# Attention over features on eight cores: GpSimd takes the heads' means and sum, and three orders change

## The chip, the cores and the metric

The kernel runs on all 8 cores of one Trainium2 chip. Each core takes 256 of the 2048 samples and works alone; the cores exchange nothing. The metric is the time of one launch on the device, in microseconds, of the slowest core.

## What is computed

A recommendation model: 13 numeric and 26 categorical features a sample become 39 tokens of 64 numbers, three attention layers with two heads run over them, and a dot product with a sigmoid gives one number a sample.

```python
x = concat([num[:, :, None] * W_num + b_num, cat_tables[arange(26), cat]], axis=1)   # (B, 39, 64)
for l in range(3):
    Q, K, V = x @ W_Q[l].T, x @ W_K[l].T, x @ W_V[l].T            # two heads of 32
    attn = softmax(einsum('bqhd,bkhd->bhqk', Q, K) / sqrt(32))
    x = einsum('bhqk,bkhd->bqhd', attn, V) @ W_O[l].T + x @ W_Res[l].T
y = sigmoid(x.reshape(B, -1) @ W_final.T + b_final)
```

## The kernel before

A core's samples are cut into 22 chunks of 12 samples (2 groups of 2 x 3 samples); the last is smaller. The weights are multiplied with one another at the start, so that a layer has one matrix for its scores and one for its values, and the third layer's values are folded with the final weights: `worth` is what each key would add to the output, and only its mean under the softmax is needed.

A chunk passes through a pipeline of steps that is written out by hand, the same for each engine. In step i the chunk `this` is in layer 0 (the first layer), `past1` in layer 1, `past2` in layer 2, `past3` and `past4` in the last sums; `ahead1` to `ahead3` are chunks whose tokens are gathered or turned. What sets the order is thus the program text of each engine, and semaphores between the engines. Each engine runs its own list in order.

- TensorE (lines 518 to 613): `turn` transposes tokens, `project_keys`, `project_values` and `project_worth` multiply by weights, `score` makes the scores into the one PSUM tile `ps_s`, `turn_probs` turns the probabilities, `skip_into` writes the residual product into `ps_y` and `mix_values` adds the attention's output to it. `turn_probs` waits for `r_done`, the completion of `skip_into`, as they share a bank.
- VectorE (lines 835 to 864): for each layer `maxima` (L746), `subtract` (L753), `sums` (L727) and `invert` (L733); for the first two layers `probabilities` (L739). For the end `head_logits` (L767) sums `gain` over the keys into `num_h`, `head_means` (L774) multiplies it by `inv` into `part_h`, and `add_heads` (L779) adds the two heads of `part_h` into `partial`. `skip_logits` (L761) sums the residual's part.
- ScalarE (lines 689 to 716): copies out of PSUM (`take_x`, `take_y`, `take_keys`, `take_values`, `take_worth`, all L631), three masked copies in `spread` (L670) and the exponentials (L679).
- GpSimd (lines 342 to 358): three gathers of table rows a step (L247, L255), the numeric tokens (L278, L288), `multiply_skip` (L297, writes `skip`) and `multiply_worth` (L307, writes `gain`). The first gather of a step waits for the completion of the first layer's values (`val_done[0]`), the last for the third layer's scores.

After the last step TensorE sums `partial` over the rows, waits for nothing but `fin_done` and `skip_summed`, and a short chain makes the sigmoid.

## Time and profile before

| what | us |
|---|---|
| median of 3 runs | 270.93 |
| lowest and highest | 269.55, 272.57 |
| the profiled execution | 269.27 |
| its spans, core by core | 261.4 to 267.4 |
| span of the profiled core (2) | 267.4 |
| TensorE busy | 231.8 (87%) |
| VectorE busy | 210.8 (79%) |
| ScalarE busy | 176.3 (66%) |
| GpSimd busy | 134.9 (50%) |

The profile is of one execution, on its slowest core. In it PE is TensorE's matmuls, PEld its weight loads, DVE is VectorE, ACT is ScalarE and POOL is GpSimd. A row of a timeline gives the start, the time from the first start to the last end of the instructions that it merges, the engine, the line, the operation, the tiles and their shapes; in square brackets stands for how long the engine sat idle before and what ended it. Instructions of VectorE and ScalarE overlap by about 0.1 us, as the next starts while the last drains. The ends of matmuls are modelled.

### The profile page before, as it was taken

How to read it: one execution, taken by the hardware profiler on the slowest of the kernel's cores; microseconds unless marked ns; L12 is line 12 of the kernel's file. 1: busy time of each engine (PE TensorE's matmuls, PEld its weight loads, DVE VectorE, ACT ScalarE, POOL GpSimd, SP SyncE). 2: the span in 40 equal slices, each digit the busy share in tenths (PEclk: the TensorE clock that was granted, in tenths of full speed). 3: DMA queues.
4: the chain of work that ended last, by engine and by line, in shares of the span. 5: the costliest groups of instructions: out<-in, count | busy, mean ns of one | idle time of the engine just before them, and what ended most of it. 6: DMA issues, size and time to landing. Idle time of an engine off the chain costs nothing.

```text
span 267.4 us, 12443 instructions; the slowest of 8 cores (261.4 to 267.4 us)
## 1 busy us (share of the span) xinstructions
PE 231.8 (87%) x5457; PEld 182.4 (68%) x5457; DVE 210.8 (79%) x432; ACT 176.3 (66%) x398; POOL 134.9 (50%) x166
## 2 busy tenths in 40 slices
PE   5785879999999999999999999999999999877431
PEld 5653657787777777777777777778778678656321
DVE  3513456799999999999999999999999988893561
ACT  0024348878778778878868878877877877864320
POOL 4775416459448458458458457467467232022030
PEclk9999999999999999999999999999999999997655
DMA  3010000000000000000000000000000000000000
GB/s 73 16 22 12 4 12 13 13 13 10 10 13 10 10 10 13 12 12 13 10 10 13 10 10 14 10 10 15 11 10 13 6 2 5 2 2 2 0 5 0
DMA packets 3100, 3.06 MB, mean 11 GB/s; under 512 B 1918, under 2 KB 2060, under 8 KB 3046
## 3 DMA queue, kind: packets, MB, share of 16 engines
q0 software_dynamic: 2112, 1.77, 3.6%
q8 instruction: 44, 0.72, 1.2%
q1 hardware_dynamic: 686, 0.28, 0.7%
q10 hardware_dynamic: 248, 0.20, 0.3%
q14 instruction: 10, 0.08, 0.1%
HBM read 2.24 MB, written 0.00 MB: 8 GB/s over the span
## 4 chain that ended last, share of the span: by engine, by line
PE 50%; DVE 37%; ACT 4%; issue 4%; DMA 2%; POOL 0%; DVEq 0%; ACTq 0%
PE ps_ty L456 11%; PE ps_s L437 10%; PE ps_key L391 10%; DVE probs L753 8%; DVE partial L779 8%; DVE top L746 8%; PE ps_ty L425 7%; PE ps_val L402 5%; DVE probs L739 4%; DVE den L727 4%; ACT mix L670 3%; DVE inv L733 2%; PE ps_ty L447 2%; PE ps_x L378 2%; DVE partial_skip L761 1%
## 5 line engine op out<-in xcount | busy, mean ns | idle before, releaser
L670 ACT ACTIVATE mix<-ps_ty,same 117x312 f32<-117x312 f32 (+1 forms) x132 | 58.5, 516 | 26.8 <-PE ps_ty L425 26.8
L247 POOL DMA_INDIRECT tok_main<-in_tables,row_main x44 | 52.4, 1191 | 43.5 <-PE ps_val L402 33.8
L391 PE MATMUL ps_key<-x,key_w 64*64 64x234 f32 (+1 forms) x528 | 67.8, 368 | 0.9 <-ACT x L631 0.9
L746 DVE TENSOR_REDUCE top<-ps_s 103x12 f32<-103x468 f32 (+1 forms) x66 | 42.1, 638 | 20.9 <-PE ps_s L437 19.1
L631 ACT ACTIVATE keys<-ps_key 128x468 f32<-128x468 f32 (+1 forms) x66 | 37.4, 567 | 26.9 <-PE ps_key L391 26.9
L727 DVE TENSOR_REDUCE den<-probs 103x12 f32<-103x468 f32 (+1 forms) x66 | 41.8, 633 | 12.9 <-ACT probs L679 9.2
L456 PE MATMUL ps_ty<-mix,vals 117*64 117x117 f32 x688 | 45.8, 274 | 4.8 <-ACT mix L670 4.5
L425 PEld LDWEIGHTS ps_ty<-ident,probs 39*64 39x64 f32 (+1 forms) x1376 | 31.4, 132 | 23.0 <-issue 22.2
L391 PEld LDWEIGHTS ps_key<-x,key_w 64*64 64x64 f32 x528 | 42.6, 139 | 6.3 <-issue 1.4
L456 PEld LDWEIGHTS ps_ty<-mix,vals 117*64 117x64 f32 x688 | 36.1, 138 | 15.6 <-issue 14.5
L425 PE MATMUL ps_ty<-ident,probs 39*64 39x39 f32 (+1 forms) x1376 | 35.4, 224 | 12.8 <-DVE probs L739 10.8
L437 PE MATMUL ps_s<-keys,x 64*39 64x78 f32 x1548 | 43.0, 236 | 2.4 <-issue 2.3
L753 DVE TENSOR_TENSOR probs<-ps_s,top 103x468 f32<-103x468 f32 (+1 forms) x66 | 42.6, 645 | 2.3
L679 ACT ACTIVATE probs<-probs 103x468 f32<-103x468 f32 (+1 forms) x66 | 39.1, 593 | 5.4 <-DVE probs L753 5.3
L255 POOL DMA_INDIRECT tok_rest<-in_tables,row_rest x22 | 22.0, 998 | 37.4 <-PE ps_val L402 34.4
L437 PEld LDWEIGHTS ps_s<-keys,x 64*39 64x39 f32 x1548 | 32.0, 115 | 10.9 <-issue 8.1
L402 PE MATMUL ps_val<-val_w,x 64*53 64x128 f32 (+1 forms) x688 | 33.2, 284 | 0.3 <-issue 0.3
L297 POOL TENSOR_TENSOR skip<-x,skip_w 128x234 f32<-128x234 f32 (+1 forms) x22 | 14.6, 663 | 33.7 <-ACT x L631 33.2
L739 DVE TENSOR_TENSOR probs<-probs,inv 103x468 f32<-103x468 f32 (+1 forms) x44 | 28.4, 645 | 1.5
L307 POOL TENSOR_TENSOR gain<-probs,worth 103x468 f32<-103x468 f32 (+1 forms) x22 | 25.9, 1180 | 3.2 <-ACT probs L679 3.2
L447 PE MATMUL ps_ty<-x,res_w 64*64 64x234 f32 (+1 forms) x176 | 27.2, 367 | 0.0
L631 ACT ACTIVATE vals<-ps_val 117x512 f32<-117x512 f32 (+1 forms) x44 | 25.9, 588 | 0.0
(86 smaller groups left out, 233.7 us busy)
## 6 DMA issues: line engine op xcount, KB each, us to landing
tok_main<-in_tables,row_main POOLq DMA_INDIRECT x44
tok_rest<-in_tables,row_rest POOLq DMA_INDIRECT x22
key_in<-in_w_key ACTq DMA_DIRECT2D x1, 144.0 KB, 2.8
val_in<-in_w_val SPq DMA_DIRECT2D x1, 144.0 KB, 4.0
res_w<-in_wres_t SPq DMA_DIRECT2D x2, 32.0 KB
num_in<-in_num ACTq DMA_DIRECT2D x1, 52.4 KB
fin_in<-in_w_fin SPq DMA_DIRECT2D x1, 41.8 KB
cat_sb<-in_cat SPq DMA_DIRECT2D x1, 27.1 KB
```

What stands on the lines that cost most here:

```text
L247: pool.indirect_dma_start(out=tok_main[:, c, t, :], out_offset=None, in_=tab_rows, in_offset=bass.IndirectOffsetOnAxis(ap=row_main[:, c, t ...
L391: last = nc.tensor.matmul(ps_key[half, h * G * TOK:h * G * TOK + groups_in(c) * TOK], key_w[half, n, h, :], tokens_of(n, c)[half], start=T ...
L402: last = nc.tensor.matmul(ps_val[first:end, t, g * H * E:(g + 1) * H * E], x[n][half, c % 2, g, first:end], val_w[half, n, :, :].rearrange ...
L425: last = nc.tensor.matmul(ps_ty[first:end, g, k:k + F], probs[n][0][rows, t, h, :, :].rearrange("p j k -> p (j k)")[:, first:end], ident[r ...
L437: last = nc.tensor.matmul(to[:, :, j, :], x[n][half, c % 2, g, j * F:(j + 1) * F], keys[n][half, g, j, :, :], start=True, stop=True, skip_ ...
L456: last = nc.tensor.matmul(ps_y[E * t:E * (t + 1), g * TOK:(g + 1) * TOK], vals[n][:, t, g, h, :], mix[n][:, t * H + h, :, g, :], start=Fal ...
L631: return nc.scalar.activation(to, of, ACT.Copy)
L670: last = nc.scalar.activation(mix[n][:, :, j, 0:groups_in(c), :].rearrange("p n g q -> p g n q"), ps_ty[0:TOK, 0:groups_in(c), TURNED:TURN ...
L679: nc.scalar.activation(probs_of(n, c)[0:rows], probs_of(n, c)[0:rows], ACT.Exp, scale=SCALE).then_inc(exp_ready[n], 1)
L727: nc.vector.tensor_reduce(den[n][0:rows].rearrange("p t h j -> p (t h j)"), probs_of(n, c)[0:rows].rearrange("p t h j k -> p (t h j) k"), ...
L746: nc.vector.tensor_reduce(top[n][0:rows].rearrange("p t h j -> p t (h j)"), ps_s[0:rows, :, 0:J * H * F].rearrange("p t (r k) -> p t r k", ...
L753: nc.vector.tensor_tensor(probs_of(n, c)[0:rows].rearrange("p t h j k -> p t (h j) k"), ps_s[0:rows, :, 0:J * H * F].rearrange("p t (r k) ...
```

## The change

GpSimd takes `head_means` and `add_heads` from VectorE, around its second gather; VectorE sums the gain at the very start of a step. Because the small tiles are now shared between engines, `invert` of the last layer and `head_logits` wait for `part_done`, and `head_means` waits for `fin_done`. On GpSimd a step's first gather waits for the first layer's scores instead of its values. On TensorE the second layer's residual product moves ahead of the first layer's scores, and the second layer's keys ahead of the first layer's values. On ScalarE the second layer's output is copied ahead of the next chunk's tokens.

```diff
+                def head_means(c):
+                    rows = rows_in(c)
+                    pool.wait_ge(inv_ready[last_l], c + 1)
+                    pool.wait_ge(num_done, c + 1)
+                    if c:
+                        pool.wait_ge(fin_done, c)
+                    nc.gpsimd.tensor_tensor(part_h[0:rows], num_h[0:rows], inv[last_l][0:rows], ALU.mult).then_inc(part_done, 1)
+
+                def add_heads(c):
+                    rows = rows_in(c)
+                    pool.wait_ge(part_done, c + 1)
+                    nc.gpsimd.tensor_tensor(partial[0:rows, :, c, :], part_h[0:rows, :, 0, :], part_h[0:rows, :, 1, :],
+                                            ALU.add).then_inc(fin_done, 1)
...
                     if this is not None:
-                        pool.wait_ge(val_done[0], this + 1)
+                        pool.wait_ge(s_done[0], this + 1)
                     gather_next(i, 0)
                     if ahead2:
                         multiply_numbers(ahead2)
                         add_bias(ahead2)
+                    if past4 is not None:
+                        head_means(past4)
                     gather_next(i, 1)
+                    if past4 is not None:
+                        add_heads(past4)
...
                 def invert(n, c):
                     rows = rows_in(c)
                     dve.wait_ge(den_ready[n], c + 1)
+                    if n == last_l and c:
+                        dve.wait_ge(part_done, c)
...
                     dve.wait_ge(gain_ready, c + 1)
+                    if c:
+                        dve.wait_ge(part_done, c)
...
+                    if past4 is not None:
+                        head_logits(past4)
                     if this is not None:
                         maxima(0, this)
                         subtract(0, this)
-                    if past4 is not None:
-                        head_logits(past4)
                     if past3 is not None:
                         sums(2, past3)
-                    if past4 is not None:
-                        head_means(past4)
...
-                    if past4 is not None:
-                        add_heads(past4)
```

TensorE, from one step into the next, before: the first matmul of each group with its waits. L413 is `project_worth`, L437 `score` of the first layer, L447 `skip_into` and L425 `turn_probs` of the second layer, L402 `project_values` of the first layer, L391 `project_keys` of the second layer and L378 `turn`.

```order
L413 MATMUL ps_val<-x,out_w 39x117 [waits val_ready1,out_kept]
...
L437 MATMUL ps_s<-keys,x 39x2x39 [waits sub_ready2,key_ready0,x_ready0]
...
L447 MATMUL ps_ty<-x,res_w 64x234 [waits x_ready1]
...
L425 MATMUL ps_ty<-ident,probs 64x39 [waits r_done1,p_ready1,mix_ready0]
...
L402 MATMUL ps_val<-val_w,x 64x128 [waits val_ready2]
...
L391 MATMUL ps_key<-x,key_w 64x234 [waits x_ready1,key_ready0]
...
L378 MATMUL ps_x<-ident,tok_main 128x2x52 [waits num_ready,x_ready0,rest_in1,main_in2]
```

The same place of the change, where the lines stand 18 further down.

```order
L431 MATMUL ps_val<-x,out_w 39x117 [waits val_ready1,out_kept]
...
L465 MATMUL ps_ty<-x,res_w 64x234 [waits x_ready1]
...
L455 MATMUL ps_s<-keys,x 39x2x39 [waits sub_ready2,key_ready0,x_ready0]
...
L443 MATMUL ps_ty<-ident,probs 64x39 [waits r_done1,p_ready1,mix_ready0]
...
L409 MATMUL ps_key<-x,key_w 64x234 [waits x_ready1,key_ready0]
...
L420 MATMUL ps_val<-val_w,x 64x128 [waits val_ready2]
...
L396 MATMUL ps_x<-ident,tok_main 128x2x52 [waits num_ready,x_ready0,rest_in1,main_in2]
```

The residual product went from directly ahead of the turning, which waits for its `r_done1`, to ahead of the scores, with its wait for `x_ready1` (ScalarE's copy of the first layer's output) in front of them. The keys and the values changed places.

GpSimd, one step before, from the first gather on (L255 and L247 are gathers, L278 and L288 the numeric tokens).

```order
L255 DMA tok_rest<-in_tables,row_rest 104x64 [waits x_turned,val_done0]
L278 TENSOR_TENSOR tok_mul<-num_in 78x128 [waits num_ready]
L288 TENSOR_TENSOR tok_num<-tok_mul,num_in 78x128 [waits x_turned,mul_done]
L247 DMA tok_main<-in_tables,row_main 104x64 [waits x_turned]
L297 TENSOR_TENSOR skip<-x,skip_w 128x234 [waits skip_summed,x_ready2]
L307 TENSOR_TENSOR gain<-probs_1,worth 103x468 [waits num_done,exp_ready2,val_ready2]
L247 DMA tok_main<-in_tables,row_main 104x64 [waits x_turned,s_done2]
```

The same of the change.

```order
L255 DMA tok_rest<-in_tables,row_rest 104x64 [waits x_turned,s_done0]
L278 TENSOR_TENSOR tok_mul<-num_in 78x128 [waits num_ready]
L288 TENSOR_TENSOR tok_num<-tok_mul,num_in 78x128 [waits x_turned,mul_done]
L317 TENSOR_TENSOR part_h<-num_h,inv 103x12 [waits fin_done,num_done,inv_ready2]
L247 DMA tok_main<-in_tables,row_main 104x64 [waits x_turned]
L322 TENSOR_TENSOR partial<-part_h 103x2x3 [waits part_done]
L297 TENSOR_TENSOR skip<-x,skip_w 128x234 [waits skip_summed,x_ready2]
L307 TENSOR_TENSOR gain<-probs_1,worth 103x468 [waits num_done,exp_ready2,val_ready2]
L247 DMA tok_main<-in_tables,row_main 104x64 [waits x_turned,s_done2]
```

The two products stand on either side of the second gather, and the first gather has another semaphore to wait for.

## Rows read from the trace of the kernel before

**Rows 1.** Busy us by stretch: PE, PEld, DVE, ACT, POOL, clock, DMA share, GB/s

```profile
150.70:160.80 10.10, 9.72 (x260) 7.68 (x254) 9.49 (x19) 8.01 (x19) 6.12 (x7) 1.00 0.06 11
```

**Rows 2.** Timeline of TensorE, steady steps: start, us, engine, line, operation, tiles, shapes

```profile
159.90 0.62 PE L425 MATMUL ps_ty<-ident,probs 39*64 39x39 f32 x31 [0.38 <-DVE probs L739]
...
210.46 0.45 PE L425 MATMUL ps_ty<-ident,probs 39*64 39x39 f32 x18 [0.43 <-DVE probs L739]
```

**Rows 3.** Timeline of TensorE, the last step with no past4

```profile
49.13 0.62 PE L425 MATMUL ps_ty<-ident,probs 39*64 39x39 f32 x31
...
52.88 0.61 PE L447 MATMUL ps_ty<-x,res_w 64*64 64x234 f32 x4
53.30 0.75 PE L391 MATMUL ps_key<-x,key_w 64*64 64x234 f32 x5
...
57.71 0.59 PE L437 MATMUL ps_s<-keys,x 64*39 64x78 f32 x24
58.11 0.57 PE L447 MATMUL ps_ty<-x,res_w 64*64 64x234 f32 x4
58.84 0.38 PE L425 MATMUL ps_ty<-ident,probs 39*64 39x39 f32 x12
```

**Rows 4.** Timeline of VectorE in a steady step

```profile
163.41 0.65 DVE L739 TENSOR_TENSOR probs<-probs,inv 103x468 f32<-103x468 f32 x1
...
165.41 1.39 DVE L779 TENSOR_TENSOR partial<-part_h 103x6 f32<-103x6 f32 x1
166.72 0.22 DVE L733 RECIPROCAL inv<-den 103x12 f32<-103x12 f32 x1
```

**Rows 5.** Instructions on the tile partial: ns min/median/max, first and last start

```profile
L779 DVE TENSOR_TENSOR partial<-part_h x22: 147/1398/1432, 64.3 to 260.6; 103x6 f32<-103x6 f32 x21, 39x6 f32<-39x6 f32 x1
```

**Rows 6.** Timeline of GpSimd in the same steady step

```profile
161.34 0.99 POOL L255 DMA_INDIRECT tok_rest<-in_tables,row_rest  x1 [3.49 <-PE ps_val L402]
...
163.48 1.47 POOL L247 DMA_INDIRECT tok_main<-in_tables,row_main  x1 [0.18 <-issue]
164.99 0.65 POOL L297 TENSOR_TENSOR skip<-x,skip_w 128x234 f32<-128x234 f32 x1
165.59 1.17 POOL L307 TENSOR_TENSOR gain<-probs,worth 103x468 f32<-103x468 f32 x1
```

**Rows 7.** Timeline of VectorE, the last step with no past4

```profile
57.83 0.65 DVE L739 TENSOR_TENSOR probs<-probs,inv 103x468 f32<-103x468 f32 x1
```

**Rows 8.** Groups by line and shape on GpSimd: count, busy us, mean ns, idle

```profile
L307 POOL TENSOR_TENSOR gain<-probs,worth 103x468 f32<-103x468 f32 x21 | 24.8, 1180 | 0.0
...
L278 POOL TENSOR_TENSOR tok_mul<-num_in 78x128 f32<-78x128 f32 x22 | 9.1, 414 | 3.8 <-PE ps_val L402 3.3
```

**Rows 9.** Timeline of ScalarE, the last step with no past4

```profile
52.42 0.37 ACT L631 ACTIVATE x<-ps_ty 128x234 f32<-128x234 f32 x1
...
57.55 0.37 ACT L631 ACTIVATE x<-ps_ty 128x234 f32<-128x234 f32 x1
```

**Rows 10.** Timeline of GpSimd at the end

```profile
258.23 1.17 POOL L307 TENSOR_TENSOR gain<-probs,worth 39x468 f32<-39x468 f32 x1 [3.22 <-ACT probs L679]
```

**Rows 11.** Timeline of VectorE at the end

```profile
258.59 0.83 DVE L774 TENSOR_TENSOR part_h<-num_h,inv 103x12 f32<-103x12 f32 x1
...
259.68 0.57 DVE L767 TENSOR_REDUCE num_h<-gain 39x12 f32<-39x468 f32 x1
...
260.56 0.16 DVE L779 TENSOR_TENSOR partial<-part_h 39x6 f32<-39x6 f32 x1
```

**Rows 12.** Timeline of GpSimd: two gathers beside a VectorE product

```profile
21.95 1.02 POOL L247 DMA_INDIRECT tok_main<-in_tables,row_main  x1 [0.18 <-issue]
...
60.29 0.99 POOL L255 DMA_INDIRECT tok_rest<-in_tables,row_rest  x1 [3.08 <-PE ps_val L402]
```

**Rows 13.** Timeline of VectorE: the products that start during these gathers

```profile
22.31 0.65 DVE L739 TENSOR_TENSOR probs<-probs,inv 103x468 f32<-103x468 f32 x1
...
60.73 0.30 DVE L774 TENSOR_TENSOR part_h<-num_h,inv 103x12 f32<-103x12 f32 x1
```

More of the change, by code:

```diff
@@ L525, in _ @@
                         values_taken = (val_ready[last_l], past3 + 1)
+                    if past2 is not None:
+                        wait(*y_taken)
+                        pe.wait_ge(x_ready[1], past2 + 1)
+                        skip_into(1, past2)
+                        y_taken = (x_ready[2], past2 + 1)
                     if this is not None:
@@ L533, in _ @@
                     if past2 is not None:
-                        wait(*y_taken)
-                        pe.wait_ge(x_ready[1], past2 + 1)
-                        skip_into(1, past2)
-                        y_taken = (x_ready[2], past2 + 1)
-                    if past2 is not None:
                         wait(*turned_taken)
@@ L545, in _ @@
                         turned_taken = (mix_ready[1], past2 + 1)
-                    if this is not None:
-                        wait(*values_taken)
-                        project_values(0, this)
-                        values_taken = (val_ready[0], this + 1)
                     if past1 is not None:
@@ L556, in _ @@
                         keys_taken = (key_ready[1], past1 + 1)
+                    if this is not None:
+                        wait(*values_taken)
+                        project_values(0, this)
+                        values_taken = (val_ready[0], this + 1)
                     if ahead1:
@@ L701, in _ @@
                         take_keys(1, past1)
+                    if past2 is not None:
+                        take_y(1, past2)
                     if ahead1:
                         take_x(ahead1)
-                    if past2 is not None:
-                        take_y(1, past2)
                     if this is not None:
@@ L766, in head_logits @@
                     dve.wait_ge(gain_ready, c + 1)
+                    if c:
+                        dve.wait_ge(part_done, c)
                     nc.vector.tensor_reduce(num_h[0:rows].rearrange("p t h j -> p (t h j)"),
                                             gain[0:rows].rearrange("p t h j k -> p (t h j) k"), AX, ALU.add).then_inc(num_done, 1)
-                def head_means(c):
-                    rows = rows_in(c)
-                    dve.wait_ge(inv_ready[last_l], c + 1)
-                    dve.wait_ge(num_done, c + 1)
-                    nc.vector.tensor_tensor(part_h[0:rows], num_h[0:rows], inv[last_l][0:rows], ALU.mult).then_inc(part_done, 1)
-                def add_heads(c):
-                    rows = rows_in(c)
-                    dve.wait_ge(part_done, c + 1)
-                    nc.vector.tensor_tensor(partial[0:rows, :, c, :], part_h[0:rows, :, 0, :], part_h[0:rows, :, 1, :],
-                                            ALU.add).then_inc(fin_done, 1)
                 dve.wait_ge(cat_loaded, 16)
```

## Prediction, made before the kernel ran

> **What bounds the kernel now.** I read the busy table by stretches first. In a steady step of 10.1 us TensorE is busy 9.72 us, VectorE 9.49 us, ScalarE 8.01 us and GpSimd 6.12 us [rows 1]. Two engines look full, so the table alone doesn't say which of them sets the step. TensorE's clock is granted in full there (1.00).
>
> The timelines do. I call T the moment at which TensorE starts to turn the second layer's probabilities (the L425 group that idles first). From 58.84 to 210.46 there are 15 steps, so 151.62 / 15 = 10.11 us each, and at the end of them TensorE still idles 0.43 us for VectorE's probabilities [rows 2, 3]. On VectorE's timeline nearly everything stands back to back, but one instruction is far too long: L779 adds 2 x 3 numbers a partition and takes 1.39 us [rows 4]. The row of its tile gives 147 ns at the least and 1398 ns as the median of 22 [rows 5]. GpSimd's timeline explains it: L779 is due at 165.41, while GpSimd runs skip (from 164.99) and then gain (165.59 + 1.17 = 166.76), and L779 ends just behind it [rows 4, 6]. The next VectorE instruction starts at 166.72, so the add costs 166.72 - 165.41 = 1.31 us of VectorE, in the path from the first layer's probabilities to the second's and so to T.
>
> The trace holds a comparison made by the kernel itself. The step from 49.13 to 58.84 runs all of TensorE's work, gathers included, but has no past4 yet, so no num_h, part_h or partial on VectorE. It takes 9.71 us [rows 3]. There VectorE's last probabilities end at 57.83 + 0.65 = 58.48, and TensorE starts to turn them only at 58.84: VectorE waits no more, TensorE is what is late [rows 3, 7]. So 9.71 us is the step with VectorE out of the way, and 10.11 the step with it in the way.
>
> **The change, part by part.**
>
> Means and sum to GpSimd. VectorE loses 1.31 us on its path (L779). It also loses part_h, some 0.16 us in a place where it then waits for ScalarE, so I count nothing for it. Against the 9.71 us step the path had only 0.40 us to give, since TensorE takes over: 15 steps x (10.11 - 9.71) = 6.0 us. The other 0.9 us a step becomes VectorE's idle time.
>
> GpSimd gains two small two-input products. No row has them on this engine. Below, they can't be under VectorE's 147 ns for the same add [rows 5]; above, a product of 128 columns takes 414 ns [rows 8]. From the 128-column and the 468-column products, 414 and 1180 ns, a column costs 2.25 ns and the start 126 ns, so I take 0.15 us each, with about 0.1 us of handing over. At either end they fit: GpSimd has 4 us free in a step.
>
> The gather waits for the first scores instead of the first values. GpSimd's queue behind it is: numbers, bias, means, second gather, add, skip, gain, third gather. Today it starts its first gather at 161.34, 1.44 us after T = 159.90 [rows 2, 6]. The first scores now start 0.41 us ahead of T (next paragraph) and last 0.59 us, so they end at about T + 0.2 [rows 3]; a gather has 0.18 us of issue ahead of it, so the first starts at T + 0.4 or a little later. The second started 163.48 - 161.34 = 2.14 us behind the first [rows 6]; with the means and their handing over between, about T + 2.9. All waits behind are met earlier than today: skip and gain end near T + 6.1 instead of T + 6.9. Gain is free of the path, so this is worth nothing by itself; its cover is the whole step by which gathers run ahead.
>
> The second layer's residual product (skip_into) ahead of the first scores on TensorE. Today it stands directly ahead of the turning, which waits for its completion (r_done): it starts at 58.11 and the turning at 58.84, 0.73 us for four matmuls, where the same four ahead of the third layer's keys take 53.30 - 52.88 = 0.42 us [rows 3]. So 0.31 us is waiting for its own result. The scores now fill that. But the product needs the first layer's output, which ScalarE copies at 57.55 + 0.37 = 57.92 [rows 9]. The same product a little earlier in the step starts at 52.88, 0.09 us behind the copy of 52.42 + 0.37 = 52.79 [rows 3, 9]. So it starts at 58.01, where the scores started at 57.71: 0.30 us of new waiting. Laid out: 58.01 + 0.42 = 58.43 for the scores, + 0.40 (58.11 - 57.71) = 58.83 for the turning, against 58.84. The swap gives back what it gains. Bounds: if the copy's wait is not felt, -0.3 us a step; if the wait for r_done stays as well, +0.3.
>
> Keys ahead of values, and on ScalarE take_y ahead of take_x. Both sides of these pairs are done before their readers ask: the mixing that follows waits for ScalarE's three mix copies, not for keys, values or the turned tokens. Zero; if that cover were gone, the most is one swapped copy, 0.37 us [rows 9].
>
> num_h first in the step. VectorE's probabilities end at 58.48, 0.36 us ahead of T [rows 7]. num_h takes 0.57 us for the small last chunk and hardly more for a full one (the reduction's work is the same for each partition) [rows 11]; then the first maxima, whose scores end at T + 0.2, start at T + 0.3 at the latest. Zero; without that cover at most 0.7 us, out of the 0.9 us that became free.
>
> The end. GpSimd's last gain (258.23 + 1.17) holds VectorE's part_h until 259.42 (258.59 + 0.83), and so the last num_h starts at 259.68 and the last sum ends at 260.72 [rows 10, 11]. Now num_h can start at 259.42, 0.26 us earlier, and the two small products follow it as they do today. Worth 0.3 us. The steps after 210.46 have no gathers and are bound by TensorE and ScalarE; nothing there.
>
> **Sum.** 6.0 + 0.3 = 6.3 us off. The profiled execution took 269.27 us, so 263.0; it is the lowest of those shown, and their median is 270.93. Against the median: 264.6 us, step 9.71.
>
> **A rule that speaks against it.** Two rows show what a running gather does to a VectorE product of two SBUF operands: one that starts 0.36 us into a gather of 21.95 takes 0.65 us, as always, and one that starts 0.44 us into the gather of 60.29 takes 0.30 us, where such a small product takes 0.16 with nothing beside it (260.56) [rows 11 to 13]. The other way round is dear: the gather of 163.48 takes 1.47 instead of 0.99 us, since L739 has started 0.07 us ahead of it [rows 4, 6, 12]. So I price a gather under a VectorE product at 0 to 0.15 us of VectorE. The Trainium skill (SBUF — State Buffer, the section on two separate sides) says that VectorE's two-input instructions and GpSimd's share one port pair, and that whoever starts first keeps it for the whole instruction. For L779 and gain the trace agrees (1.39 us); for a gather these two rows don't. By the rule the sum would be about 1.5 us less gain at least (a step of 9.8, first case of the next part); by the rows it stays.
>
> **The rivals.**
>
> Slower: VectorE's L739 waits for GpSimd. It is due at T + 3.51 (163.41 - 159.90), and the second gather, today 0.07 us behind it, now starts 0.6 us ahead of it. If the gather held VectorE to its end (T + 3.9), that is 0.4 us, about what L739 has in hand: a step of 9.8. If the add, skip and gain then followed with no gap, as skip and gain do ahead of L779, it would wait to T + 5.9 and the second half of the step would be 2.1 us late: 11.8 us a step, 15 x 1.7 = 25 us more, 296 us. It decides at the point whether a gather under way stops a VectorE product for all its length, and two products say no [rows 12, 13]. Chance 0.05. The whole-instruction rule of the Trainium skill's page (SBUF — State Buffer) would lead to this rival.
>
> No change: the new wait for ScalarE's copy costs its 0.30 us and the wait for r_done doesn't go. Then the step is 58.84 + 0.3 - 49.13 = 10.0 us, 1.5 us off in all, 269 us. For it speaks that the scores and the residual product use different weights and PSUM banks, and how such matmuls interleave isn't shown. Chance 0.13.
>
> More: with r_done gone and the copies a bit earlier, TensorE is no longer late and VectorE's chain sets the step again, now without L779: 58.48 + 0.09 - 49.13 = 9.44 us. 15 x 0.67 = 10 us off, 260.6 us with the end. Against it: the copy at 57.92 is itself behind TensorE's mixing. Chance 0.15.
>
> That GpSimd itself becomes the bound is out: 6.1 us busy plus two products of at most 0.41 us in a step of 9.7.
>
> **How the numbers follow.** My forecast has 0.67, with a range of its own from 263 to 266.5. The range of 260.5 to 268.0 adds most of the "more" case and leaves out the slow one and most of "no change". What a measurement of this kernel can tell from no change is about 1%, 2.7 us: faster than 268.2 are the forecast and "more", 0.82 together; within 1% "no change" and a little more, 0.13; slower 0.05.
>
> **What the profile after would show.** Right: steps of 9.7 us between the starts of the second turning; no VectorE instruction of six or twelve results over 0.35 us; VectorE idle by some 0.9 us more a step; the residual product starting about 0.09 us behind ScalarE's copy, and the turning following the scores at once, not waiting for VectorE. part_h and partial on GpSimd at 0.15 to 0.4 us each, and the second gather back to about 1.0 us, since it starts ahead of L739. Wrong: L739 over 0.8 us or starting late beside a gather; a TensorE wait ahead of the second turning; a step of 10 us with VectorE idle. I would be wrong above all if TensorE lost elsewhere in the step, with its new order, what it stops losing at T.

## The result, and the profile after

The changed kernel takes 280.51 us (median of 4 runs, 279.91 to 282.37) against 270.24 us of the kernel before: 1.041 times as long (95% interval 1.034 to 1.048). I had forecast 264.6. It is slower, and by no rival that I had named.

From the page of the profiled execution (280.31 us; core 7, 277.3 us):

```profile
PE 227.2 (82%) x5457; PEld 186.2 (67%) x5457; DVE 186.8 (67%) x388; ACT 174.7 (63%) x398; POOL 140.6 (51%) x210
```

```profile
PE 73%; ACT 11%; issue 5%; DVE 5%; DMA 2%; POOL 1%; another core or an unknown queue 1%; POOLq 0%; DVEq 0%; ACTq 0%
```

The first line is busy time by engine: VectorE fell from 210.8 to 186.8 us, TensorE from 231.8 to 227.2. The second is the chain of work that ended last: TensorE holds 73% of it and VectorE 5%, yet no engine is busy for more than 82% of the span.

The spans by core show where to look. Of the changed kernel:

```profile
core 2: 254.1 us, clock 0.970
...
core 4: 278.0 us, clock 0.962
...
die 0 (median of its cores): 255.0 us, clock 0.965
die 1 (median of its cores): 277.4 us, clock 0.968
```

And of the kernel before, in the profile that the forecast was made from:

```profile
die 0 (median of its cores): 266.9 us, clock 0.964
die 1 (median of its cores): 263.1 us, clock 0.969
```

All cores run the same program at the same granted clock (0.965 and 0.968), and yet the better half of the chip went from 263.1 to 255.0 us and the worse half from 266.9 to 277.4. The time is that of the slowest core. So two things have to be explained: on one half a gain of 8 us, a little larger than the 6.3 forecast, and on the other a loss of 10.5 us.

The busy table of one step, core 2 first and then core 4, in the columns of [rows 1]:

```profile
150.50:160.20 9.70, 9.59 (x254) 7.97 (x256) 8.21 (x17) 7.96 (x19) 6.16 (x9) 1.00 0.06 12
```

```profile
157.50:168.30 10.80, 9.65 (x253) 8.02 (x255) 8.18 (x17) 7.94 (x19) 6.34 (x9) 1.00 0.05 10
```

VectorE went from 9.49 to 8.2 us a step on both, as meant. Core 4 has the same work and 1.1 us more of time in which nobody works. The timelines of the stretch around T (the start of the second layer's turning, now L443) show where. Core 2, steady step (TensorE, ScalarE and GpSimd rows):

```profile
151.21 0.25 PE L443 MATMUL ps_ty<-ident,probs 39*53 39x39 f32 x2
...
151.28 0.61 PE L443 MATMUL ps_ty<-ident,probs 39*53 39x39 f32 x30
...
151.80 0.98 POOL L255 DMA_INDIRECT tok_rest<-in_tables,row_rest  x1 [2.27 <-PE ps_s L455]
152.06 1.35 ACT L688 ACTIVATE mix<-ps_ty,same 117x312 f32<-117x312 f32 x3 [0.48 <-PE ps_ty L443]
...
160.83 0.25 PE L443 MATMUL ps_ty<-ident,probs 39*53 39x39 f32 x2
```

The same on core 4:

```profile
158.19 0.24 PE L443 MATMUL ps_ty<-ident,probs 39*53 39x39 f32 x1
...
158.26 0.61 PE L443 MATMUL ps_ty<-ident,probs 39*53 39x39 f32 x30
...
158.78 0.98 POOL L247 DMA_INDIRECT tok_main<-in_tables,row_main  x1 [2.27 <-PE ps_s L455]
...
160.18 1.35 ACT L688 ACTIVATE mix<-ps_ty,same 117x312 f32<-117x312 f32 x3 [1.62 <-PE ps_ty L443]
...
161.67 1.02 PE L474 MATMUL ps_ty<-mix,vals 117*64 117x117 f32 x16 [1.15 <-ACT mix L688]
...
168.94 0.24 PE L443 MATMUL ps_ty<-ident,probs 39*53 39x39 f32 x1
```

On both the turning ends 0.68 us behind T and the gather starts 0.59 us behind T. On core 2 ScalarE's copy of the result starts at 152.06, 0.17 us behind the turning's end (151.89); on core 4 at 160.18, 1.31 us behind it (158.87). TensorE meanwhile runs the keys and values on both, and then on core 4 stands idle for the mix. The trace's semaphore events agree: the event that the turning's last matmul raises comes 0.43 us behind that matmul's start on core 2 and 1.55 us on core 4. The keys' and the values' signals, which follow it, are late on core 4 as well, by 0.54 and 0.22 us: all three arrive within 0.25 us of one another. The step is 160.83 - 151.21 = 9.62 us and 168.94 - 158.19 = 10.75 us. In the two steps behind the last gather it is 9.5 us on both.

The list of waits says the same as a sum; core 2, then core 4:

```profile
ACT mix L688 <- PE ps_ty L443: 16.3, 24, 2.1
```

```profile
ACT mix L688 <- PE ps_ty L443: 36.8, 24, 2.8
...
PE ps_ty L474 <- ACT mix L688: 24.0, 23, 1.2
```

The difference of 20.5 us, nearly all of it from the 17 steps with gathers, is most of the 24 us between the two cores' spans. The start, below, has the rest: core 2 reaches its first T at 35.79 us, core 4 at 40.08.

### The profile page after: what moved, and what is told of

It is laid out like the page before. It is cut to its first block, busy times and chain, and to the rows that moved or that the text cites. A ratio compares the mean times of both kernels' runs of the same rounds, so it can differ in the third digit from the quotient of the medians.

```text
span 277.3 us, 12487 instructions; the slowest of 8 cores (254.1 to 278.0 us)
## 1 busy us (share of the span) xinstructions
PE 227.2 (82%) x5457; PEld 186.2 (67%) x5457; DVE 186.8 (67%) x388; ACT 174.7 (63%) x398; POOL 140.6 (51%) x210
## 4 chain that ended last, share of the span: by engine, by line
PE 73%; ACT 11%; issue 5%; DVE 5%; DMA 2%; POOL 1%; another core or an unknown queue 1%; POOLq 0%; DVEq 0%; ACTq 0%
PE ps_ty L443 16%; PE ps_ty L474 15%; PE ps_key L409 13%; PE ps_s L455 12%; ACT mix L688 9%; PE ps_ty L465 8%; PE ps_val L420 4%; PE ps_val L431 4%; DVE top L766 1%; DMA tok_rest<-in_tables,row_rest 1%; DVE probs L773 1%; DVE probs L759 1%; DMA cat_sb<-in_cat 1%; DVE den L745 1%
## 5 line engine op out<-in xcount | busy, mean ns | idle before, releaser
L247 POOL DMA_INDIRECT tok_main<-in_tables,row_main x44 | 44.5, 1012 | 41.2 <-PE ps_s L455 33.5
L455 PE MATMUL ps_s<-keys,x 64*39 64x78 f32 x1548 | 47.4, 236 | 2.2 <-issue 1.7
L409 PEld LDWEIGHTS ps_key<-x,key_w 64*64 64x64 f32 x528 | 42.0, 138 | 5.8 <-issue 1.5
L443 PE MATMUL ps_ty<-ident,probs 39*64 39x39 f32 (+1 forms) x1376 | 35.4, 223 | 6.9 <-DVE probs L759 5.0
L455 PEld LDWEIGHTS ps_s<-keys,x 64*39 64x39 f32 x1548 | 34.5, 114 | 9.7 <-issue 7.2
L255 POOL DMA_INDIRECT tok_rest<-in_tables,row_rest x22 | 21.9, 995 | 34.3 <-PE ps_s L455 32.9
L420 PE MATMUL ps_val<-val_w,x 64*53 64x128 f32 (+1 forms) x688 | 37.9, 282 | 0.0
L443 PEld LDWEIGHTS ps_ty<-ident,probs 39*64 39x64 f32 (+1 forms) x1376 | 31.1, 132 | 9.3 <-issue 8.6
L297 POOL TENSOR_TENSOR skip<-x,skip_w 128x234 f32<-128x234 f32 (+1 forms) x22 | 19.7, 897 | 26.9 <-ACT x L649 26.9
L759 DVE TENSOR_TENSOR probs<-probs,inv 103x468 f32<-103x468 f32 (+1 forms) x44 | 28.4, 645 | 1.5
L420 PEld LDWEIGHTS ps_val<-val_w,x 64*53 64x53 f32 (+1 forms) x688 | 26.9, 130 | 0.4
```

The costliest lines, as they stand in the source:

```text
L247: pool.indirect_dma_start(out=tok_main[:, c, t, :], out_offset=None, in_=tab_rows, in_offset=bass.IndirectOffsetOnAxis(ap=row_main[:, c, t ...
L409: last = nc.tensor.matmul(ps_key[half, h * G * TOK:h * G * TOK + groups_in(c) * TOK], key_w[half, n, h, :], tokens_of(n, c)[half], start=T ...
L420: last = nc.tensor.matmul(ps_val[first:end, t, g * H * E:(g + 1) * H * E], x[n][half, c % 2, g, first:end], val_w[half, n, :, :].rearrange ...
L443: last = nc.tensor.matmul(ps_ty[first:end, g, k:k + F], probs[n][0][rows, t, h, :, :].rearrange("p j k -> p (j k)")[:, first:end], ident[r ...
L455: last = nc.tensor.matmul(to[:, :, j, :], x[n][half, c % 2, g, j * F:(j + 1) * F], keys[n][half, g, j, :, :], start=True, stop=True, skip_ ...
```

## The experiments

**Theories.** A: a gather that is issued close to a completion of TensorE holds back the signal of that completion, on one half of the chip, by up to 1.2 us; what it costs depends on who waits for it. B: the new order on TensorE and ScalarE costs the time. C: GpSimd, busy at that place, stands in VectorE's or ScalarE's way. B and C fit badly with two halves, but nothing in the traces excluded them. Below, "held half" is the half whose signals come late; by how much is read from the trace's semaphore events as above, against the same signal with no gather near. Experiments are timed against the kernel before on their own chip.

**e9, the changed kernel again**, in a later run.

> The changed kernel as it is, on the chip of the other runs. The time should be 280 us again. In the first run cores 4 to 7 were the slow ones (278 against 255 us), in the experiments so far cores 0 to 3: if the half belongs to the chip or the run, cores 0 to 3 are the slow ones here; if it belongs to the kernel, cores 4 to 7.

Measured: 282.67 us, ratio 1.049 (1.045 to 1.053), cores 0 to 3 at 276.9 to 279.6 us and cores 4 to 7 at 254.2 to 255.8. The held half is no property of the program: here it is the other one, as it was in the kernel before.

**e1, the gather back behind the values.**

```diff
-                        pool.wait_ge(s_done[0], this + 1)
+                        pool.wait_ge(val_done[0], this + 1)
```

> The changed kernel with one line undone: a step's first gather waits for the first layer's values again, all the rest stays. In the changed kernel cores 0 to 3 run a step in 9.63 us and cores 4 to 7 in 10.75 us, and on the latter the completion of the second layer's turning reaches ScalarE 1.5 us behind its last matmul's start instead of 0.3 to 0.4, just as the first gather has begun. Theory A (the gather that starts at that moment holds back TensorE's completion): with the gather some 1.7 us later, all eight cores step at 9.6 to 9.7 us, and the slowest core takes 256 to 262 us. Rival B (the new order of TensorE's and ScalarE's work costs the time on these cores): cores 4 to 7 stay at 10.7 us, 280 us.

Measured: 280.86 us, ratio 1.036 (1.028 to 1.045); steps 9.93 us on one half and 10.2 to 10.6 on the other. With gathers starting at T+2.28, T+4.88 and T+8.05, the late signals are now the second layer's mixed values (0.29 us), the first layer's turning (0.41) and its mixed values (0.34). The hold moved with the gathers; moving a gather back doesn't remove it. The 280 us are the number of rival B, but the steps aren't: B has 10.7 us on one half and leaves the other alone. And this run has a second cost that isn't the hold. On the half that isn't held a step takes 9.93 us, not 9.62, and there VectorE idles 1.18 us in every step until GpSimd has made `skip` (on both halves), which the later gathers push back in GpSimd's list; the changed kernel has no such wait.

**e2, the gather behind the turning.**

```diff
-                    if this is not None:
+                    if past2 is not None:
+                        pool.wait_ge(t_done[1], past2 + 1)
+                    elif this is not None:
                         pool.wait_ge(s_done[0], this + 1)
```

> The changed kernel, but a step's first gather waits for the completion of the second layer's turning (the very semaphore that came late), so it starts about 1.1 us behind the start of the turning instead of 0.6. Theory A: that semaphore comes 0.3 to 0.4 us behind the last matmul's start on all cores, steps of 9.6 to 9.8 us everywhere, 256 to 262 us, unless the next completion, that of the keys 0.4 us behind the gather's start, is held instead; then ScalarE has until 2.5 us after the turning's start to take the keys, and the step still loses less than 0.5 us. Rival B: 280 us, as the order of TensorE is unchanged.

Measured: 266.64 us, ratio 0.986 (0.980 to 0.992), with the order on TensorE and ScalarE as changed: B alone doesn't explain the loss. Steps 9.54 us on one half, 9.88 on the other. What is left is visible on core 2, where the second gather starts 0.15 us behind the second layer's scores:

```profile
160.29 0.62 PE L457 MATMUL ps_s<-keys,x 64*39 64x78 f32 x24
...
160.44 1.02 POOL L247 DMA_INDIRECT tok_main<-in_tables,row_main  x1 [0.21 <-issue]
...
161.88 0.65 DVE L768 TENSOR_REDUCE top<-ps_s 103x12 f32<-103x468 f32 x1 [0.60 <-PE ps_s L457]
```

The scores end at 160.91 and VectorE's maxima start at 161.88, 0.97 us behind; on core 4 they start 0.29 us behind. It isn't the turning that is special, it is what completes beside a gather.

**e3, TensorE's and ScalarE's orders undone** (the three swaps of skip/scores, keys/values and take_y/take_x), **and e4, the means alone** (the same, and the gather behind the values). e3's edit; e4 has e1's line in addition:

```diff
                     if past2 is not None:
-                        take_y(1, past2)
                     if ahead1:
                         take_x(ahead1)
+                    if past2 is not None:
+                        take_y(1, past2)
...
```

> The changed kernel with the orders on TensorE and ScalarE undone (residual product behind the first scores, values ahead of keys, tokens copied ahead of the second layer's output); GpSimd keeps the means and the sum, and the first gather still waits for the first scores. These scores now end about 0.6 us ahead of the turning's start, so the gather starts about 0.9 us earlier against it. Theory A: the turning's completion then falls about 1.0 us behind the gather's start; if it is held there too, the step is over 10 us on some cores, if not, it is 9.7 us everywhere. Rival B: 9.7 us everywhere, 263 us. The two part only if a late completion shows; the position of the late completions against the gathers is what this run is for.

> Only the first part of the change: GpSimd takes means and sum (and VectorE sums the gain first), gather on the first values, TensorE and ScalarE in the order of before. By the prediction's working 9.71 us a step and about 264 us. If GpSimd's two products themselves did harm (rival C, a VectorE product that waits for GpSimd's port), the steps would stay above 10 us on all cores. Theory A expects 9.7 us, with late completions of single matmul groups of 0.1 to 0.4 us at most.

Measured: e3 274.21 us, ratio 1.013 (1.007 to 1.020), steps 9.70 and 10.2 us; e4 276.07 us, ratio 1.019 (1.012 to 1.026), steps 9.70 and 10.0 to 10.4. On the half that isn't held both give the 9.71 us of my forecast. On the held half e3's turning is late by 0.53 us and in e4 the second layer's scores by 1.24 in most steps and the residual product by 0.74. So the orders are worth 9.70 - 9.62 = 0.08 us a step, a gain, where nothing is held. On the held half they cost 0.5: e3's step there is 10.2 us, the changed kernel's 10.7. Without the swap of residual product and scores the first gather starts 0.2 us ahead of T and holds the turning for 0.53 us; with it the gather starts 0.59 us behind T, just ahead of the turning's completion, and holds it for 1.2. The loss takes the new wait and the new order together. And the part that I had thought safe, the means on GpSimd with no other part, already makes the kernel 1.9% slower. It moves the second gather from 0.24 us ahead of the completion of the second layer's scores to 0.05 us ahead of it, and VectorE waits for these. (Late by 1.24 us in 10 of the 15 steps, by 0.54 in the others.)

**e5, the wait alone**, in the kernel before.

> The kernel before, with one line of the change: the first gather waits for the first layer's scores (s_done[0]) instead of its values. Theory A (a gather that starts shortly ahead of a completion that TensorE posts holds that post back by about 1.2 us on the cores of one half of the chip): the gather starts about 0.4 us behind the start of the second layer's turning, so the turning's completion at T+0.8 is held, the step of four cores grows from 10.11 to 10.6 to 10.8 us, and the kernel takes 277 to 284 us. Theory B (what costs time in the changed kernel is its new order on TensorE and ScalarE): the line alone changes nothing, 270 us.

Measured: 275.70 us, ratio 1.022 (1.016 to 1.029); steps 9.70 us on one half, 10.2 on the other (turning late by 0.50 us). I had expected 10.6 to 10.8 us on the held half, 277 to 284 us, and no gain on the other. The tile's row on core 4, against 146/1576/1594 ns on core 4 of before:

```profile
L779 DVE TENSOR_TENSOR partial<-part_h x22: 158/508/523, 60.7 to 250.1; 103x6 f32<-103x6 f32 x21, 39x6 f32<-39x6 f32 x1
```

With the gathers earlier, skip and gain no longer run beside L779. Where nothing is held, this line alone is worth the same 0.4 us a step as moving the products to GpSimd.

**e8, fills for gathers.** The direct test of A against C:

```diff
+                def fill_main(c, t):
+                    if c >= 4:
+                        pool.wait_ge(x_turned, c - 3)
+                    fill_junk()
+                    nc.gpsimd.memset(tok_main[:, c, t, :], 0.25).then_inc(main_set, 1)
...
-                                gather_main(2 * m, k)
+                                fill_main(2 * m, k)
```

> The changed kernel, with every gather of the loop's steps replaced by a GpSimd fill of about 1 us at the same place and a short fill of its token tile; the rows of the table for chunks 2 to 21 are thereby left out of what is computed. Theory A: what holds TensorE's posts is the gather itself, so the step falls to 9.5 to 9.7 us on all eight cores, cores 0 to 3 and 4 to 7 are within 2 us of each other, and the kernel takes 256 to 260 us. Theory C (GpSimd being busy at this place delays the others, through its side of the SBUF or through what it does later): 280 us as the changed kernel.

Measured: 259.27 us, ratio 0.962 (0.956 to 0.968). The halves are alike, at 9.54 us a step:

```profile
die 0 (median of its cores): 254.4 us, clock 0.962
die 1 (median of its cores): 253.7 us, clock 0.966
```

And GpSimd is as busy at that place, with the same wait ahead of it (core 2):

```profile
149.96 0.93 POOL L269 MEMSET junk<- 104x1000 f32 x1 [2.27 <-PE ps_s L480]
150.83 0.15 POOL L282 MEMSET tok_rest<- 104x64 f32 x1
```

Every signal comes as long behind its matmul on core 2 as on core 4. C falls and A stands: the gathers cause it, not GpSimd's being busy. (The kernel with fills leaves the gathered rows of chunks 2 to 21 out of the result, as e13 below leaves out half of them; both are there for their times only.) By the same comparison gathers cost the other half next to nothing: 255.0 us in the changed kernel against 254.

**e13, half the rows.**

> The changed kernel with the step's gathers cut to 52 of their 104 rows; the other half of the token rows of chunks 2 to 21 is thereby left out of what is computed (and two fills are added ahead of the loop, about 2 us). If the hold lasts as long as GpSimd writes the gather, it shrinks with the rows: the turning's completion is held by about 0.6 us instead of 1.24, a step of 10.1 to 10.3 us on the held half and 270 to 275 us. If the hold has a length of its own, 10.7 us and 280 to 283 us.

Measured: 284.36 us, ratio 1.051 (1.043 to 1.059), steps 10.7 us, the turning late by 1.16 us as in e9. A first gather of 52 rows takes GpSimd 0.93 us instead of 0.98. Core 2:

```profile
159.45 0.93 POOL L250 DMA_INDIRECT tok_main<-in_tables,row_main  x1 [2.32 <-PE ps_s L461]
...
160.79 0.94 ACT L694 ACTIVATE mix<-ps_ty,same 117x312 f32<-117x312 f32 x2 [1.56 <-PE ps_ty L449]
```

ScalarE starts 1.34 us behind the gather's start, against 160.18 - 158.78 = 1.40 us in the changed kernel. It belongs to the gather as such, not to how much it fetches. The packets in the changed kernel's trace say so too: those that carry a gather's rows start 1.60 to 1.73 us behind the gather's start, and its landing is signalled from 1.94 us on. The held turning's signal has arrived by then, 1.38 us behind the start. So the hold falls into GpSimd's issue of the gather (0.98 us) and the 0.4 us behind it, and neither the transfer nor its completion makes it.

**e7, e11, e12, e10: where the gathers do no harm.** All have e2's first gather. e7 has the second straight behind the first; e11 behind the second layer's scores; e12 behind GpSimd's skip product; e10 behind the first layer's mixed values (y_done[0]). e11's edit on e2:

```diff
-                    gather_next(i, 1)
                     if past4 is not None:
                         add_heads(past4)
+                    if past1 is not None:
+                        pool.wait_ge(s_done[1], past1 + 1)
+                    gather_next(i, 1)
                     if past2 is not None:
                         multiply_skip(past2)
```

> The changed kernel, with the step's first gather behind the completion of the second layer's turning, and the second gather straight behind the first (the third stays). The gathers then start at T+1.03, T+2.04 and T+7.2. Theory A: the second layer's scores complete 1.5 us behind a gather's start and are no longer held (0.9 us with one gather at T+3.36); what is held meanwhile is read from T+3.3 on anyway. Steps of 9.55 to 9.70 us on all cores and 257 to 261 us. Rival A2 (a held post costs wherever a gather stands, since two in a row hold for 2 us and more): the residual product's completion at T+3.3 comes late and the kernel stays at 264 to 268 us.

Measured: 273.71 us, ratio 1.013 (1.007 to 1.019), 10.15 us on the held half, 9.54 on the other: rival A2, and more of it than I had given it. The second gather of core 2, between the mixed values and ScalarE's copy of them:

```profile
162.38 1.02 PE L476 MATMUL ps_ty<-mix,vals 117*64 117x117 f32 x16
162.44 0.98 POOL L247 DMA_INDIRECT tok_main<-in_tables,row_main  x1 [0.30 <-issue]
...
164.03 0.37 ACT L651 ACTIVATE x<-ps_ty 128x234 f32<-128x234 f32 x1 [0.86 <-PE ps_ty L476]
```

The matmuls end at 163.40 and ScalarE starts at 164.03, 1.59 us behind the start of the second gather. A second gather lengthens the hold.

> As e2, but the second gather waits for the second layer's scores (s_done[1]), so it starts near T+4.1 instead of T+3.36. Theory A: the scores are free, but the second product of the residual of the first layer completes at T+4.4, 0.3 us into the gather, and the first layer's turning waits for it: held to T+5.5, a step of 10.1 to 10.4 us on the held half, 270 to 276 us. If a completion 0.3 us into a gather is not held (keys' completions at 0.2 to 0.6 us were not), 9.6 us and 258 to 260 us.

Measured: 265.93 us, ratio 0.986 (0.976 to 0.995), 9.71 us on the held half. The residual product completes about 0.25 us into the gather and is not late, though theory A had it held; the third gather, 0.3 us later than in e2, holds the mixed values by 0.22 us.

> As e2, but GpSimd issues the second gather behind its product with the skip weights, near T+5.1. Theory A: the first layer's turning completes at T+5.66, 0.55 us into the gather, and ScalarE awaits it: held to T+6.4, a step of 10.1 to 10.3 us on the held half, 270 to 274 us. If what is 0.5 us into a gather is not held, 9.6 us and 258 to 260 us.

Measured: 272.69 us, ratio 1.011 (1.009 to 1.014), 10.19 us on the held half, as expected. The first layer's turning, 0.79 us into the gather, is late by 0.63 us.

> The changed kernel with the first gather behind the second layer's turning (as in e2) and the gather that started at T+3.36 moved behind the first layer's mixed values and residual (y_done[0], about T+8.3, so a start near T+8.5), into the stretch in which GpSimd is idle. Theory A (a hold costs only if it falls on a completion that an engine awaits on the path): the second layer's scores are no longer held; what completes within 1.3 us of the new start are the worth (T+8.85), which has slack, and the first layer's residual of the next step (T+9.4), read only when the weights are ready 0.4 us later. Steps of 9.55 to 9.75 us on the held half as well, kernel 257 to 262 us. Rival A3 (the worth's completion is held to T+9.8 and ScalarE, which works in order, is late for the exponentials behind it): 9.9 us or more and 266 to 272 us.

Measured: 267.05 us, ratio 0.990 (0.982 to 0.998), 9.96 us on the held half: rival A3's numbers. The second layer's scores are free, but the worth is late by 0.31 us, the residual by 0.47 and the next scores by 0.25. TensorE now waits for the residual that I had thought in time:

```profile
155.67 0.99 POOL L247 DMA_INDIRECT tok_main<-in_tables,row_main  x1 [0.71 <-PE ps_ty L478]
...
157.09 0.63 PE L447 MATMUL ps_ty<-ident,probs 39*64 39x39 f32 x31 [0.21 <-PE ps_ty L469]
```

**e14, the start too.** e11, and in the first two steps:

```diff
                     if past2 is not None:
                         pool.wait_ge(s_done[2], past2 + 1)
+                    elif this is not None:
+                        pool.wait_ge(t_done[0], this + 1)
                     gather_next(i, 2)
```

> As e11, and in the first two steps, which have no second or third layer yet, the third gather waits for the first layer's turning (t_done[0]). In e11 the held half reaches its first turning of the second layer 4 us behind the other half (39.95 against 35.86 us), and there the turnings of the first layer are held by 0.59 us (at 23.9 us) and by 1.92 us (at 33.6 us, with two gathers in a row), the second layer's values by 1.23 us. Theory A: with the holds off these completions the held half reaches that point about 2.5 to 3 us earlier, at 37 to 37.5 us, and the kernel takes 262 to 264 us. Rival (the start is late on that half for another reason, as slower loads): no change, 266 us.

Measured: 262.51 us, ratio 0.971 (0.959 to 0.982), the best of all that compute the whole result, and faster than both kernels (by the interval, at least 1.8% faster than before). Steps of 9.69 us are left on the held half against 9.54 on the other. Core 2 reaches its first T at 36.50 us (39.95 in e11, 39.43 in the kernel before); the two halves:

```profile
die 0 (median of its cores): 257.9 us, clock 0.963
die 1 (median of its cores): 254.1 us, clock 0.963
```

So most of the late start of the held half was the same hold. The kernel before has it too: on core 2 the first layer's turning that ends at 34.44 is late by 0.84 us and the residual product ahead of it by 0.90, and core 4 reaches its first T at 35.96. In e11 two gathers in a row, at 32.79 and 34.11, had held the first layer's turning by 1.87 us, to 1.44 us behind the start of the second.

What these runs have in common, for core 2 (us; the phase is the time from the gather's start to the moment at which the signal was due):

```
kernel   signal             phase   late by
changed* second turning     0.14    1.16
e4       second's scores    0.05    1.24 or 0.54
e2       second's scores    0.51    0.90
before   second's scores    0.24    0.41
before   residual product   0.78    0
e12      first turning      0.79    0.63
e7       turned tokens      0.04    1.42
e2       first's values     0.96    0.39
e11      residual product   0.25    0
e2       second's keys      0.49    0
e2       first's keys       0.48    0
* as e9
```

Most late signals come 1.3 to 1.5 us behind the gather's start, whenever they were due. But some at the same phase pass at once, the keys' above all, and some (before, 0.24; e10's worth; five of e4's fifteen) come after 0.6 us; e4's differ from step to step at one phase. What decides between them is open, and so is the way by which a gather holds a signal and why only half of the chip shows it. ScalarE's and VectorE's instructions that end inside a gather take as long on one half as on the other (in e9 the maxima that end 0.38 us into one: 0.645 and 0.646 us), so no such hold shows for their signals. That it is the signal and not the matmuls is read from their starts, which are the same on both halves until someone waits; their ends are modelled.

## Why the prediction was wrong, by its steps

- **The bound of before and the 9.71 us step**: right. The 1.4 to 1.6 us of L779 went, VectorE waits no more, and where nothing is held e3, e4 and e5 have 9.70 us.
- **The products on GpSimd**: 0.21 us each instead of 0.15. On core 2 the add starts beside L759 and takes longer:

```profile
L322 POOL TENSOR_TENSOR partial<-part_h x22: 187/373/397, 59.0 to 247.6; 103x6 f32<-103x6 f32 x21, 39x6 f32<-39x6 f32 x1
```

- **The times of the gathers**: T + 0.59 and T + 2.92 for T + 0.4 and T + 2.9.
- **"The gather waits for the first scores ... this is worth nothing by itself"**: this step failed, in both directions. On one half it is worth 0.4 us a step (e5), by the collision of gain and L779 that it dissolves, which I had booked for the products alone; on the other half, together with the swap that puts T against the gather, it costs 1.1 us a step in the changed kernel (10.75 against 9.62 us). My cover, that gathers run a whole step ahead, is true of the data that they bring. It says nothing of what their issue does to others, and I had looked for that at VectorE's products only. The same term was missing from the other parts that move a gather or a completion: on the held half the means with no other part (e4) and everything but the wait (e1, which also has its wait for skip) lose as well, with steps of 10.0 to 10.6 us where the sum had 9.71. Against before, the held half's 15 full steps are longer by 10.75 - 10.10 = 0.65 us, 9.8 us in all, and the two steps that took 9.70 take 10.73, 2.1 us more; the last steps and the end give some of it back, and the two medians differ by 10.3.
- **The swap of residual product and scores** "gives back what it gains": it gains a little. ScalarE's copy is followed in 0.05 us, and the turning starts while the last scores still run (151.21 and 151.22 on core 2): with the other swaps 0.08 us a step. That is so where nothing is held; on the held half the new orders cost 0.5 us a step, as e3 shows.
- **Keys/values, take_y/take_x, num_h first**: no row shows a cost; not tried one by one.
- **The end**, 0.3 us: 0.05. The last num_h starts 0.03 us behind the last gain instead of 0.28 (270.57 on core 4), but the two small products then take longer on GpSimd: from the gain's end to the last sum's end are 1.27 us (270.54 to 271.81), before 1.32 (259.40 to 260.72).
- **The rule weighed**, VectorE's product waiting for all of a gather: it doesn't. L759 starts 0.73 us into the second gather and takes its 0.65 us (154.13 and 154.86 on core 2):

```profile
154.13 1.02 POOL L247 DMA_INDIRECT tok_main<-in_tables,row_main  x1 [0.21 <-issue]
...
154.86 0.65 DVE L759 TENSOR_TENSOR probs<-probs,inv 103x468 f32<-103x468 f32 x1
```

  The slower rival built on it didn't come. The Trainium skill (SBUF — State Buffer, the section on two separate sides) has that whole-instruction lock, for a VectorE instruction with two SBUF inputs, only against a GpSimd instruction that reads SBUF. For two products side by side the trace agrees with it: GpSimd's add, due while L759 still runs, takes 0.37 us on core 2 and 0.21 on core 4, where it stands apart.
- **The range** (260.5 to 268.0) and 0.05 for slower were taken from one core's timeline. The kernel before had the sign: spans of 266.9 and 263.1 us for the same program at nearly the same clock (0.964 and 0.969), and core 2's second scores late by 0.41 us beside the gather of 163.48. I had read neither. With them, moving three gathers by 1 us would have been a change of unknown sign. The sign was faint: the steps of before are 10.10 us on both halves in spite of the late scores, and the halves differ by what happens ahead of the first T (39.43 us on core 2, 35.96 on core 4).

## What to carry to other kernels

Where an engine issues gathers in a tight loop, look at what completes beside each: place it behind the completion that the next engine waits for, not just ahead of it, and don't put two in a row. Here three waits chosen this way took the changed kernel from 1.041 to 0.971 of the time before, with the same work. It has to be tried each time, as some completions beside a gather passed at once. Compare the cores before believing a timeline: two halves with different spans at one clock are a mechanism at work, and the slower half sets the time. And a step called free because its data come early enough is only priced for its data.

## What was not expected of the hardware

- A gather issued by GpSimd delays TensorE's completion signals on four of the eight cores by 0.2 to 1.4 us, up to 1.9 us with two in a row; on the other four by some 0.1 us (0.11 for the scores of e2). A fill of the same length delays none.
- The delay is over before the gather's rows move: the late turning's signal arrives 1.38 us behind the gather's start, the packets with the rows start at 1.60 to 1.73 us.
- Signals behind a held one are held with it: in the changed kernel the turning's, the keys' and the values' arrive within 0.25 us.
- The hold is as long with 52 rows as with 104 (1.16 us in both), and GpSimd's own time for a gather hardly falls (0.93 and 0.98 us).
- Two gathers in a row have 0.30 us between them, where one behind a product has 0.18 to 0.21.
- Which half is held differed: cores 4 to 7 in the first run of the changed kernel, cores 0 to 3 in the kernel before and in all experiments, which ran on three chips.
